# Expert outputs accumulated in three DRAM sums with six output buffers, in place of two sums and four buffers

### Which function is being tuned?

```python
def _moe(hidden_states, gate_w, wg, wu, wd):      # E = 64 experts, K = 8, CAP = 64 slots each
    ...
    w, sel = jax.lax.top_k(probs, K)
    w = w / jnp.sum(w, axis=-1, keepdims=True)
    ...
    xin = jnp.zeros((E, CAP + 1, Hd), x.dtype).at[eid, slot].set(x[tok])
    inp = xin[:, :CAP]
    h = jax.nn.silu(jnp.einsum('ech,ehi->eci', inp, wg)) * jnp.einsum('ech,ehi->eci', inp, wu)
    out = jnp.einsum('eci,eih->ech', h, wd)
    out_pad = jnp.concatenate([out, jnp.zeros((E, 1, Hd), out.dtype)], axis=1)
    g = out_pad[eid, slot] * (w.reshape(-1) * valid.astype(w.dtype))[:, None]
    y = jnp.zeros((T, Hd), x.dtype).at[tok].add(g)
```

### Which lines change?

- Three DRAM sums instead of two, used in turn: an add waits for the add three before it instead of the one two before it. The third sum is filled with zeros too.
- Six `OS` buffers instead of four: a copy into `OS` waits for the add six before it.
- Each sequence is read back with three DMAs instead of two, and POOL adds six partial rows (three instructions, the first half as large again) instead of four (two instructions).
- The DVE code of the experts is written out for all 32 pairs instead of a loop with registers over six turns of four.
- One wait of POOL at the start is on `zero_ready`, a few memsets of DVE later than `setup_done`.

```diff
+NSUM = 3
+OUTS = 6
...
-        OS = sb("OS", [128, RING, D])
+        OS = sb("OS", [128, OUTS, D])
...
-            for q, first in ((0, B * S), (1, 0)):
+            for q, first in ((0, B * S), (1, 0), (2, 0)):
                 sp.dma_start(summed[q][first:2 * YR, :].rearrange("(p n) d -> p n d", p=128),
                              YS[:, 0:1, :].to_broadcast([128, (2 * YR - first) // 128, D])).then_inc(sum_begun, 16)
...
-                for q in range(2):
+                for q in range(NSUM):
                     sp.dma_start(YL[:, u, 2 * q:2 * q + 2, :],
                                  sums[q][b * S:b * S + S, :, :]).then_inc(yl_in[u], 16)
...
-            for q in range(2):
-                sp.wait_ge(added[q], NPE // 2 * 16)
+            for q in range(NSUM):
+                sp.wait_ge(added[q], len(range(q, NPE, NSUM)) * 16)
...
-            nc.vector.memset(negroot[:, :], -0.5).then_inc(setup_done, 1)
+            nc.vector.memset(negroot[:, :], -0.5)
...
-            def slots_out(i, v):
-                j, u = i * RING + v, v % 2
+            def slots_out(j):
+                u = j % 2
                 dve.wait_ge(down_psum, j + 1)
-                if not (isinstance(i, int) and j < RING):
-
-                    dve.wait_ge(added[u], i * (RING // 2 * 16) - 32 + v // 2 * 16 + 16)
-                nc.vector.tensor_copy(OS[:, v, :], bank[6 + u][:, 0:D]).then_inc(os_ready, 1)
...
+                if j >= OUTS:
+
+                    dve.wait_ge(added[(j - OUTS) % NSUM], (j - OUTS) // NSUM * 16 + 16)
+                nc.vector.tensor_copy(OS[:, j % OUTS, :], bank[6 + u][:, 0:D]).then_inc(os_ready, 1)
...
-            hidden(0, 0)
-            for v in range(RING):
-                expert_body(0, v, True)
-            with dve.Fori(1, NPE // RING - 1) as i:
-                ch.enter(i - 1, RING)
-                for v in range(RING):
-                    expert_body(i, v, True)
-                ch.leave(NPE // RING - 2)
-            for v in range(RING):
-                expert_body(NPE // RING - 1, v, v + 1 < RING)
+            hidden(0)
+            for j in range(NPE):
+                if j + 1 < NPE:
+                    hidden(j + 1)
+                slots_out(j)
...
-            pool.wait_ge(setup_done, 1)
+            pool.wait_ge(zero_ready, 1)
...
                 pool.wait_ge(os_ready, j + 1)
-                if j >= 2:
-                    pool.wait_ge(added[j % 2], j // 2 * 16)
+                if j >= NSUM:
+                    pool.wait_ge(added[j % NSUM], j // NSUM * 16)
                 hold(pool)
                 nc.gpsimd.indirect_dma_start(
-                    summed[j % 2], bass.IndirectOffsetOnAxis(ap=SI[:, j:j + 1], axis=0), OS[:, j % RING, :], None,
-                    bounds_check=2 * YR - 1, oob_is_err=True, compute_op=ALU.add).then_inc(added[j % 2], 16)
+                    summed[j % NSUM], bass.IndirectOffsetOnAxis(ap=SI[:, j:j + 1], axis=0), OS[:, j % OUTS, :], None,
+                    bounds_check=2 * YR - 1, oob_is_err=True, compute_op=ALU.add).then_inc(added[j % NSUM], 16)
...
-                pool.wait_ge(yl_in[u], b * 16 + (32 - 16 * u))
+                pool.wait_ge(yl_in[u], b * (8 * NSUM) + (16 * NSUM - 8 * NSUM * u))
                 hold(pool)
-                ch.link(nc.gpsimd.tensor_tensor(YL[:, u, 0:2, :], YL[:, u, 0:2, :], YL[:, u, 2:4, :], ALU.add))
-                nc.gpsimd.tensor_tensor(X[:, b, :], YL[:, u, 0, :], YL[:, u, 1, :], ALU.add).then_inc(x2_ready, 1)
+                ch.link(nc.gpsimd.tensor_tensor(YL[:, u, 0:3, :], YL[:, u, 0:3, :], YL[:, u, 3:6, :], ALU.add))
+                ch.link(nc.gpsimd.tensor_tensor(YL[:, u, 0, :], YL[:, u, 0, :], YL[:, u, 1, :], ALU.add))
+                nc.gpsimd.tensor_tensor(X[:, b, :], YL[:, u, 0, :], YL[:, u, 2, :], ALU.add).then_inc(x2_ready, 1)
```

More of the change, by code:

```diff
@@ L163, in build @@
         wslot = sb("wslot", [128, 2, 1])
-        OS = sb("OS", [128, RING, D])
-        YL = NV[:, 0:2 * 4 * D].rearrange("p (u q d) -> p u q d", u=2, q=4)
+        OS = sb("OS", [128, OUTS, D])
+        YL = NV[:, 0:2 * 2 * NSUM * D].rearrange("p (u q d) -> p u q d", u=2, q=2 * NSUM)
         YS = sb("YS", [128, 2, D])
         sent = nc.dram_tensor("sent", (128 * NPE, XT), fp32, kind="Internal").ap()
-        summed = [nc.dram_tensor(f"summed{q}", (2 * YR, D), fp32, kind="Internal").ap() for q in range(2)]
+        summed = [nc.dram_tensor(f"summed{q}", (2 * YR, D), fp32, kind="Internal").ap() for q in range(NSUM)]
         CB = [sb(f"CB{k}", [128, B, DC], bf16) for k in range(3)]
@@ L225, in build @@
         held = sem("held")
-        setup_done = sem("setup_done")
         fold_a1 = sem("fold_a1"); fold_a1_out = sem("fold_a1_out")
@@ L249, in build @@
         hT_ready = sem("hT_ready"); down_psum = sem("down_psum"); os_ready = sem("os_ready")
-        added = [sem("added0"), sem("added1")]; zero_ready = sem("zero_ready"); tok_ready = sem("tok_ready"); blank_ready = sem("blank_ready")
+        added = [sem(f"added{q}") for q in range(NSUM)]; zero_ready = sem("zero_ready"); tok_ready = sem("tok_ready"); blank_ready = sem("blank_ready")
         sum_begun = sem("sum_begun"); idx_ready = sem("idx_ready")
@@ L349, in rows_gone @@
             def rows_gone(n):
-                sp.wait_ge(sum_begun, (2 + n + 1) * 16)
+                sp.wait_ge(sum_begun, (NSUM + n + 1) * 16)
                 sp.wait_ge(rn_ready, n)
@@ L384, in _ @@
                 weights_in(j + NW)
-            sums = [summed[q].rearrange("(e r) d -> r e d", e=2) for q in range(2)]
+            sums = [summed[q].rearrange("(e r) d -> r e d", e=2) for q in range(NSUM)]
             def sums_in(b, u):
                 since(sp, x2_ready, b - 1)
-                for q in range(2):
+                for q in range(NSUM):
                     sp.dma_start(YL[:, u, 2 * q:2 * q + 2, :],
@@ L1093, in _, with hidden @@
                 attend(b, b % 4)
-            def hidden(i, v):
-                j, u = i * RING + v, v % 2
-                dve.wait_ge(ring_in[v], i * 16 + 16)
-                nc.vector.tensor_scalar(SI[:, bass.ds(j, 1)] if not isinstance(j, int) else SI[:, j:j + 1],
-                                        XG[:, v, XW:XT], CO[:, C_HALF:C_HALF + 1], None, ALU.add)
+            def hidden(j):
+                v, u = j % RING, j % 2
+                dve.wait_ge(ring_in[v], j // RING * 16 + 16)
+                nc.vector.tensor_scalar(SI[:, j:j + 1], XG[:, v, XW:XT], CO[:, C_HALF:C_HALF + 1], None, ALU.add)
                 for e in range(2):
-                    w = XG[64 * e:64 * e + 64, v, bass.ds(j * 2 + D + e, 1)]
+                    w = XG[64 * e:64 * e + 64, v, j * 2 + D + e:j * 2 + D + e + 1]
                     nc.vector.tensor_scalar(wslot[64 * e:64 * e + 64, u, :], w, 0.5, None, ALU.mult)
@@ L1709, in add @@
                 pool.wait_ge(os_ready, j + 1)
-                if j >= 2:
-                    pool.wait_ge(added[j % 2], j // 2 * 16)
+                if j >= NSUM:
+                    pool.wait_ge(added[j % NSUM], j // NSUM * 16)
                 hold(pool)
                 nc.gpsimd.indirect_dma_start(
-                    summed[j % 2], bass.IndirectOffsetOnAxis(ap=SI[:, j:j + 1], axis=0), OS[:, j % RING, :], None,
-                    bounds_check=2 * YR - 1, oob_is_err=True, compute_op=ALU.add).then_inc(added[j % 2], 16)
-            pool.wait_ge(sum_begun, (2 + B) * 16)
+                    summed[j % NSUM], bass.IndirectOffsetOnAxis(ap=SI[:, j:j + 1], axis=0), OS[:, j % OUTS, :], None,
+                    bounds_check=2 * YR - 1, oob_is_err=True, compute_op=ALU.add).then_inc(added[j % NSUM], 16)
+            pool.wait_ge(sum_begun, (NSUM + B) * 16)
             for j in range(NPE):
@@ L1777, in _ @@
             with pool.Fori(1, B // 2 - 3) as i:
-                ch.enter(i - 1, 2)
+                ch.enter(i - 1, 4)
                 for u in range(2):
```

### Where does the old version spend its time?

One profiled execution on the slowest core, in us unless ns is written; L12 is line 12 of the kernel. 1 busy time (PEld: TensorE's weight loads), 2 busy tenths in 40 slices (PEclk: granted clock), 3 DMA queues, 4 the chain that ended last, 5 costly groups with the idle time before them and its releaser, 6 DMA issues.

```text
span 696.0 us, 14054 instructions
## 1 busy us (share of the span) xinstructions
PE 556.7 (80%) x4162; PEld 386.6 (56%) x4162; DVE 466.3 (67%) x1380; ACT 405.0 (58%) x1092; POOL 344.5 (49%) x462
## 2 busy tenths in 40 slices
PE   5995989999999999674477866049888889869886
PEld 4885777777787777454344533035454455425554
DVE  1246477777777787654234554178999999859995
ACT  1246676876666666313323422027888888858886
POOL 3411136666566666656234655476565563234441
PEclk9998899999999999786767997558999999989999
DMA  9869992212000100088899775633222200000001
GB/s 331 305 197 221 279 323 75 80 53 73 31 26 18 45 13 12 10 236 231 248 275 286 138 109 77 136 121 98 63 81 84 84 23 13 0 1 24 30 30 38
DMA packets 57712, 78.56 MB, mean 113 GB/s; under 512 B 10851, under 2 KB 45181, under 8 KB 57536
## 3 DMA queue, kind: packets, MB, share of 16 engines
q1 hardware_dynamic: 42304, 63.18, 29.9%
q0 software_dynamic: 10752, 9.51, 7.7%
q10 hardware_dynamic: 4608, 5.26, 2.8%
HBM read 49.27 MB, written 44.38 MB: 135 GB/s over the span
## 4 chain that ended last, share of the span: by engine, by line
issue 14%; DMA 14%; DVE 13%; POOL 5%; PE 4%; ACT 2%; DVEq 1%; SPq 0%; POOLq 0%; ACTq 0%
DMA summed<-OS,SI 13%; DVE nm L1156 3%; POOL rstd L1648 1%; POOL X L1739 1%; POOL sent L1664 1%; DVE RD L1164 1%; PE PS L751 1%; PE PS L733 1%; PE PS L848 1%; ACT P L1546 1%; DVE M L1237 1%; DVE st L1313 1%; DVE OA L1165 1%; DMA NV<-summed 1%; DVE WOW L1174 1%
## 5 line engine op out<-in xcount | busy, mean ns | idle before, releaser
L1664 POOL DMA_INDIRECT sent<-XR,where x128 | 134.8, 1053 | 45.5 <-issue 39.6
L1408 ACT ACTIVATE P<-PS,nmx 128x128 f32<-128x128 f32 x256 | 91.2, 382 | 21.3 <-DVE nmx L961 21.3
L1546 ACT ACTIVATE P<-PS 128x512 f32<-128x512 f32 x128 | 72.7, 598 | 12.5 <-PE PS L751 10.8
L1713 POOL DMA_INDIRECT summed<-OS,SI x32 | 50.0, 1562 | 57.9 <-issue 24.3
L1156 DVE TENSOR_REDUCE nm<-PS 128x8 f32<-128x1024 f32 x64 | 77.7, 1215 | 1.1 <-PE PS L733 0.7
L511 PE MATMUL PS<-xnT,NV 128*128 128x128 f32 x512 | 61.3, 279 | 0.8 <-ACT xnT L1395 0.8
L562 PE MATMUL PS<-NV,MID 128*128 128x256 f32 x256 | 61.7, 386 | 0.0
L511 PEld LDWEIGHTS PS<-xnT,NV 128*128 128x128 f32 x512 | 60.1, 195 | 2.8 <-issue 1.0
L1408 ACT ACTIVATION_READ_ACCUMULATOR P<-PS,nmx 128x1 f32 x256 | 56.3, 220 | 0.0
L751 PE MATMUL PS<-WOW 120*128 120x512 bf16 x128 | 47.2, 392 | 5.4 <-ACT P L1546 2.8
L1648 POOL TENSOR_TENSOR rstd<-veps,negroot 128x1 f32<-128x1 f32 x48 | 27.8, 578 | 47.1 <-DVE veps L936 41.4
(11 more groups left out here) (238 smaller groups left out, 1251.4 us busy)
## 6 DMA issues: line engine op xcount, KB each, us to landing
NV<-summed SPq DMA_DIRECT2D x32, 256.0 KB, 3.0
sent<-XG SPq DMA_DIRECT2D x1, 5136.0 KB, 31.7
XG<-sent ACTq DMA_DIRECT2D x32, 160.5 KB, 3.4
summed<-YS SPq DMA_DIRECT2D x1, 4224.0 KB, 29.7
WOW<-wgu SPq DMA_DIRECT2D x9, 384.0 KB, 5.0
turned<-KKA SPq DMA_DIRECT2D x16, 192.0 KB, 3.4
WOW<-turned SPq DMA_DIRECT2D x16, 192.0 KB, 2.4
WOW<-fold SPq DMA_DIRECT2D x3, 992.0 KB, 14.3
```

What stands on the lines that cost most here:

```text
L1408: ins = nc.scalar.activation(P[:, u, h, :], bank[h // 4][:, (h % 4) * 128:(h % 4) * 128 + 128], ACT.Exp, bias=nmx[:, u, h:h + 1], accum_ou ...
L1546: nc.scalar.activation(PE1[:, kv, :], bank[4 + kv % 2], ACT.Exp, scale=SCALE1).then_inc(e_ready, 1)
L1664: nc.gpsimd.indirect_dma_start(sent, bass.IndirectOffsetOnAxis(ap=where[:, r, k:k + 1], axis=0), XR[:, r, :], None, bounds_check=E * CAP - ...
L1713: nc.gpsimd.indirect_dma_start(summed[j % 2], bass.IndirectOffsetOnAxis(ap=SI[:, j:j + 1], axis=0), OS[:, j % RING, :], None, bounds_check ...
```

### How long did it take before?

| | us |
|---|---|
| median of 3 runs | 696.54 |
| lowest and highest | 695.25, 698.05 |
| the profiled execution | 697.8 |
| its span in the profile | 696.0 |
| PE busy | 556.7 (80%) |
| DVE busy | 466.3 (67%) |
| ACT busy | 405.0 (58%) |
| POOL busy | 344.5 (49%) |
| first and last start of an add into a sum | 350.9, 442.7 |
| first and last start of a read of a sum | 446.6, 551.0 |

### What happened to the run time?

The kernel now needs 0.77% less time.

| | before | after |
|---|---|---|
| median of 20 runs each (us) | 695.5 | 690.39 |
| lowest and highest | 692.41, 698.45 | 685.71, 693.87 |
| ratio after to before, 95% interval | | 0.9923, 0.9907 to 0.9939 |
| span of the profiled execution | 696.0 | 689.0 |

The change makes the kernel 0.8% faster. The net is small because two larger differences stand against each other. The execution of before that was profiled took 697.8 us, 2.3 us over the median of its 20 runs, and that of after 690.99 us, so the traces differ by 7.0 us where the medians differ by 5.1.

What follows compares the result with a forecast made beforehand. The prediction took the expert stage to be bound by its chain of adds, not by an engine. From 696.5 us, minus 14 for the adds, plus 6 for the fill and 2 for steady turns gave 690.5 us, range 684 to 698.

Steps and rivals of the forecast that it cites:

- That the adds, and not an engine, bound the stage: Expert stage: the chain of adds sets its length, 25 adds in 71.8 us, while PE's compute ends well before they drain.
- Minus 14 us from the pairs behind 395 us, nothing ahead of it: Expert stage: 18 pairs behind 395 us take 38 us, not 52; little gained earlier, with DMA engines 97% busy.
- 2.1 us as the pace of compute: Expert stage: PE's 20.0 us for 11 pairs gives 1.8 us a pair, some 2.1 us with handovers.
- 1.45 us as POOL's pace of adds: Expert stage: POOL's 15.95 us for 11 adds, 1.45 us each, allows one pair per 1.8 us.
- No more than 17 us by the DMA share: Expert stage: DMA share times length over three stretches is 76 of 96 us, bounding the gain with the last landing's tail.
- the rival behind it: Expert stage: shared DMA engines limit adds in flight, drain saves only 5 us, giving 700.5; slower by over 0.5%: 0.13.
- Plus 6 us in the fill of the second attention: Second attention's start: POOL's totals grow 1.4 us each and a third read adds about 1.2 us, 6 us on the path.
- Plus 2 us in the steady turns: Second attention: longer totals exceed POOL's 1.20 us idle, so 0.2 us a turn over 12 turns may show.
- Plus 0 to 1 us for the third zero fill: First attention: zeroing the third sum is off the path and costs 0 to 1 us.

### Why was the prediction right, and which sizes were off?

**Main cause.** The kernel is 5 us faster (695.5 to 690.39 us) because a third DRAM sum lets an expert pair's add wait for the add three before it instead of two before it. The adds were what paced the second half of the expert stage: over its last 16 steps one started every 2.76 us, and every 1.98 us after the change. In the traces the stage from the first output copy to the first read of a sum fell from 97.0 to 81.2 us. With three sums and only four output buffers the kernel took 688.32 us (ratio 0.9905, 0.9872 to 0.9938); with two sums and six buffers it took 693.69 us (0.9974, 0.9943 to 1.0005). With the third sum written but left unread, so that a third of the expert rows is missing from the output, the kernel took 677.70 us, which is 17.65 us less than before. About 12.7 of these are given back by reading three sums instead of two and adding six partial rows instead of four.

**That the adds, and not an engine, bound the stage: right.** The prediction read it from a chain of 25 adds in 71.8 us with PE busy for 7.8 of the last 24 us. After the change the chain runs through the reads of the expert rows and a round of matmuls and activations, and DVE's waits for adds fell from 21.3 us in 15 waits to 3.0 us in 2. The PE clock is not what shortened the stage, though it was granted higher after the change (0.88 and 1.00 in the two parts up to the last copy, 0.80 and 0.91 before): with two sums and six buffers it was 0.95 and 0.99 there, and the stage still took 95.8 us.

**Minus 14 us from the pairs behind 395 us, nothing ahead of it: right, slightly small.** The stage lost 15.8 us in the two traces. The first 15 steps from copy to copy, where the DMA engines are 98% busy, kept their length (43.65 and 43.77 us); over all six profiles they took 40.7 to 43.8 us, with no order between two sums and three. 11.3 us come from the next 16 steps and 4.6 us from a shorter tail after the last copy. The prediction took 2.1 us as the pace of compute where 1.92 us was measured. It also read 1.45 us as POOL's pace of adds, from 15.95 us of 11 instructions. An add keeps POOL busy for 1.55 us, and no two start closer than 1.85 us, so POOL is hardly faster than compute; the error did not show because compute is still the slower of the two.

**No more than 17 us by the DMA share: not a firm bound, and the rival behind it fell.** The change stayed under it with 15.8 us, but with three sums and four buffers the stage was 19.1 us shorter than before (77.9 us). The strongest way to a slower kernel was that adds in flight are limited by the DMA engines they share. With up to three in flight the median from issue to landing went from 4.4 to 4.2 us over the stage, and from 4.1 to 3.9 us behind the DMA-bound part, so no holding up of one by another shows. The Trainium skill, in "DMA: Bandwidth & Descriptors", section "Anatomy of one DMA — SWDGE (gpsimd) path", says that the fixed cost of a DMA from GpSimd is mostly the time until the last write is confirmed, not setup. No run here parts an add's time to landing into such pieces. What the traces show is that this time can be overlapped: over the whole stage an add starts every 2.96 us with two sums and every 2.43 us with three, at much the same time to landing.

**Plus 6 us in the fill of the second attention: the mechanism was right, the size too small.** It measured 9.6 us up to the fifth sequence's queries, and 10.3 us to the end. The prediction counted two totals (POOL's adding up of one sequence's partial rows) and then "two or three more", at 1.4 us each, and 1.2 us for the read; its own terms add up to 6.8 to 8.2 us and not to 6. Seven totals stand in POOL's order before the fifth queries, each 1.3 us longer with its gaps (1.80, 0.72 and 0.72 us where it was 1.26 and 0.73), and the first total starts 2.2 us later after the first read. That makes 11.3 us, of which part falls into time that POOL had idle before (0.35 us ahead of the second total, and 2.81 us ahead of the fourth sequence's last piece of queries, where 2.10 us is left). With the third sum read but not added the kernel took 680.58 us, so POOL's work is 9.8 us of the price and the read 2.9 us; the prediction had 1.2 us for the read. The Trainium skill, in "GPSIMD Engine Reference", section "Elementwise — side-by-side cycle accounting", gives 4497 ns for a GpSimd `tensor_tensor` add of 2048 float32. Divided out, that is an estimate of 2.2 ns per element, and the trace agrees roughly: 256 elements more took 0.54 us, 2.1 ns each.

**Plus 2 us in the steady turns: too large.** Eleven turns grew by 0.4 us in all against the profile of before. The prediction's reading was that the longer total uses up POOL's 1.20 us of idle time and overshoots by 0.2 us. The idle time is gone, and DVE's wait for POOL's result `rstd` between 480 and 600 us grew from 1.9 to 3.0 us, but a turn grew by no more than 0.1 us. Against the run with the third sum unread (103.0 us for those eleven turns) it is 1.2 us.

**Plus 0 to 1 us for the third zero fill: nothing was seen.** The first copy came 1.5 us earlier, not later. Over six profiles it came at 346.7 to 350.2 us, with and without the third fill, so a cost of 1 us would not stand out. Between 100 and 200 us the DMA share is 0.31 instead of 0.19 and PE as busy as before (92.6 and 92.4 us).

The total of 690.5 us met the measured 690.39 us in part because errors cancelled: 1.8 us too little won in the stage and 1.5 us of an earlier first copy that was not foreseen stand against 2.3 us more lost afterwards than the 8 us forecast. By the run with the third sum unread both terms were further off: 17.65 us won where 14 were forecast, and 12.7 us lost where 8 were. That the total came so close is luck. By the spans the kernel gained 7.0 us where 6 were forecast; by the medians of 20 runs it gained 5.1 us, from 695.5 us, which is 1 us below the 696.54 us that the prediction started from.

### What carries over to other kernels?

A chain of dependent DMAs, each waiting for the last to land, is shortened by more independent targets and not by more source buffers: first ask which wait would still hold with infinite buffers. Then count what merging the targets costs, and count it in the order of the engine that merges: all the merges that stand ahead of the first full turn are on the path, while later ones may fit into idle time. Here the third target was worth 2.7% before that price and 0.8% after it, and four buffers were enough (688.32 us with four, 690.39 us with six).

### What did the runs show of the hardware?

- Indirect adds into three different DRAM tensors overlap at no cost to each that shows (median 4.4 us to landing with two sums, 4.2 us with three and six buffers, 4.5 us with three and four buffers), with the DMA engines 83% busy in the stretch where the adds are 1.90 us apart.
- POOL's issue of such an add takes 1.55 us, and the closest two starts are 1.85 us apart, so about 1.85 us per pair is an estimate of what POOL allows whatever the number of sums. The compute of a pair runs at 1.90 us, so a fourth sum should have nothing left to win in the middle stretch. This was not tried.
- PE does no matmul from 422.60 to 445.10 us. Its granted clock, 1.00 while it was busy before that, is 0.75 on average up to 429.30 us and then 0.50 (the lower level, 1.2 GHz) to 445.10 us. Over the fill from 429.30 to 482.99 us it is 0.68, and 0.71 over the fill of the kernel before, so in both kernels the fill runs partly on the lower clock. How much of the fill's length that is was not separated.
